# Cross-attention: value products of two key tiles made together at every second step

## The diff under test

Value products are issued at odd steps for the tiles t - 1 and t, and at the last step (12) for tile 12 alone. The ring of exponentials has eight slots, and ScalarE waits for the tile four back in place of three. The value projections of the next batch come one step later, and the last two of them stand together in the last step of a batch.

```diff
+    PROB_RING = 8
...
-        probs = sb("probs2", [P, 6, 2, T])
+        probs = sb("probs2", [P, PROB_RING, 2, T])
...
-                                              probs[0:rows, (slot + j // 2) % 6, j % 2, :], start=first, stop=last)
+                                              probs[0:rows, (slot + j // 2) % PROB_RING, j % 2, :], start=first, stop=last)
...
-                if step >= (N_GROUPS - 1) * K_TILES:
-                    project_values(b, step - (N_GROUPS - 1) * K_TILES)
+                if step > (N_GROUPS - 1) * K_TILES:
+                    project_values(b, step - (N_GROUPS - 1) * K_TILES - 1)
+                if step + 1 == N_GROUPS * K_TILES:
+                    project_values(b, K_TILES - 1)
...
-                    weigh_values(b, g, t)
+                    if t % 2 or t + 1 == K_TILES:
+                        for u in range(t - t % 2, t + 1):
+                            weigh_values(b, g, u)
...
-                    weigh_values(b, g, step)
+                    if step % 2 or step + 1 == K_TILES:
+                        for u in range(step - step % 2, step + 1):
+                            weigh_values(b, g, u)
...
-                        act.wait_ge(pv_done, at(b, N_PV, max(g * K_TILES + t - 2, -b * N_PV)))
+                        act.wait_ge(pv_done, at(b, N_PV, max(g * K_TILES + t - 3, -b * N_PV)))
...
-                if step >= (N_GROUPS - 1) * K_TILES:
-                    copy_values(b, step - (N_GROUPS - 1) * K_TILES)
+                if step > (N_GROUPS - 1) * K_TILES:
+                    copy_values(b, step - (N_GROUPS - 1) * K_TILES - 1)
...
                 if b + 1 < B and g + 1 == N_GROUPS:
+                    copy_values(b + 1, K_TILES - 2)
                     copy_values(b + 1, K_TILES - 1)
```

More of the change, by code:

```diff
@@ L2298, in exponentials @@
                     if pair == 0:
-                        act.wait_ge(pv_done, at(b, N_PV, max(g * K_TILES + t - 2, -b * N_PV)))
+                        act.wait_ge(pv_done, at(b, N_PV, max(g * K_TILES + t - 3, -b * N_PV)))
                     if not b and not g and t == 0:
                         act.wait_ge(rows_out, 32)
-                    nc.scalar.activation(probs[0:n, m % 6, :, :].rearrange("p e t -> p (e t)"), score[pair][0:n, :],
+                    nc.scalar.activation(probs[0:n, m % PROB_RING, :, :].rearrange("p e t -> p (e t)"), score[pair][0:n, :],
                                          ACT.Exp).then_inc(exp_done, 1)
```

## The program it belongs to

```python
def rms_norm(x, g):
    return x * jax.lax.rsqrt(jnp.mean(x * x, axis=-1, keepdims=True) + EPS) * g
def attention(q, k, v, kv_mask=None):
    s = jnp.einsum('bqhd,bkhd->bhqk', q, k) * SCALE
    if kv_mask is not None:
        s = jnp.where(kv_mask[:, None, None, :], s, jnp.float32(-1000000000.0))
    p = jax.nn.softmax(s, axis=-1)
    return jnp.einsum('bhqk,bkhd->bqhd', p, v)
...
img_x = attention(q, k_img, v_img)          # the first 257 context rows
txt_x = attention(q, k, v, kv_mask)         # the other 1344, masked by length
out = (txt_x + img_x).reshape(b, -1, DIM)   # 16 heads of 16
return out @ w_o.T + b_o
```

## The kernel as it stood

| | us |
|---|---|
| median of three runs | 1226.78 (1225.18 to 1228.93) |
| the profiled execution, its own time | 1223.97 |
| its span | 1222.2 |
| TensorE busy, whole span | 1133.4 (93%) |
| TensorE busy from 450 to 930 us | 460.94 of 480 |
| VectorE busy from 450 to 930 us | 337.79 |
| ScalarE busy from 450 to 930 us | 290.71 |
| granted clock of TensorE from 450 to 930 us | 1.00 of full speed |

### Its profile

One profiled execution on the slowest core, in us unless ns is written; L12 is line 12 of the kernel. 1 busy time (PEld: TensorE's weight loads), 2 busy tenths in 40 slices (PEclk: granted clock), 3 DMA queues, 4 the chain that ended last, 5 costly groups with the idle time before them and its releaser, 6 DMA issues.

```text
span 1222.2 us, 20622 instructions
## 1 busy us (share of the span) xinstructions
PE 1133.4 (93%) x7220; PEld 709.9 (58%) x7220; DVE 842.6 (69%) x1619; ACT 572.1 (47%) x1472; POOL 523.4 (43%) x695
## 2 busy tenths in 40 slices
PE   5999999999988679999999999999999999999996
PEld 2555555555556425545554655455445788888885
DVE  4866866866855567765877577756767767767766
ACT  1641641641732425565556555655666333333331
POOL 4754754654644516640566046710001334334343
PEclk9999999999998869999999999999999999999999
DMA  9000000000102493257113831282103333333311
GB/s 354 11 10 1 10 9 1 9 10 1 50 1 46 114 152 62 58 86 115 40 48 67 112 64 40 62 105 42 42 14 97 120 121 112 99 120 111 101 63 44
DMA packets 57362, 83.21 MB, mean 68 GB/s; under 512 B 9416, under 2 KB 34954, under 8 KB 57140
## 3 DMA queue, kind: packets, MB, share of 16 engines
q1 hardware_dynamic: 32564, 62.39, 23.6%
q10 hardware_dynamic: 24704, 19.60, 5.0%
HBM read 70.70 MB, written 11.27 MB: 67 GB/s over the span
## 4 chain that ended last, share of the span: by engine, by line
PE 53%; DVE 8%; ACT 3%; issue 2%; DMA 2%; POOL 0%; SPq 0%; ACTq 0%; POOLq 0%; DVEq 0%
PE outs L1697 8%; PE wide L846 8%; PE wide L1555 7%; PE xscore L1675 6%; PE wide L1641 6%; PE wide L872 4%; DVE mx_part L1937 4%; PE outs L846 4%; PE xturn L846 3%; PE xscore L872 3%; ACT probs L2302 2%; DMA key_parts<-k_parts 1%; DVE k_rest L1910 1%; PE xturn L1659 1%; PE xturn L1714 1%
## 5 line engine op out<-in xcount | busy, mean ns | idle before, releaser
L2302 ACT ACTIVATE probs<-xscore 128x512 f32<-128x512 f32 (+1 forms) x416 | 225.2, 596 | 119.1 <-PE xscore L1675 112.7
L1937 DVE TENSOR_REDUCE mx_part<-wide 128x1 f32<-128x448 f32 x384 | 214.3, 616 | 55.0 <-PE wide L1641 54.7
L1113 POOL TENSOR_TENSOR act_w<-prod,mix_w 128x512 f32<-128x512 f32 x66 | 107.0, 1622 | 183.7 <-DVE prod L1017 183.7
L1675 PE MATMUL xscore<-qTx,kTx 128*128 128x256 bf16 (+1 forms) x832 | 132.9, 276 | 12.1 <-ACT probs L2302 9.0
L1697 PE MATMUL outs<-probs,v 128*32 128x256 f32 (+2 forms) x1792 | 142.4, 392 | 0.1
L1641 PE MATMUL wide<-kTx,qT 128*128 128x448 bf16 (+1 forms) x512 | 126.8, 345 | 16.4 <-DMA kTx<-key_parts 11.0
L598 ACT ACTIVATE probs<-score,negm 128x128 f32<-128x128 f32 (+1 forms) x256 | 104.1, 419 | 60.8 <-DVE negm L391 52.5
L542 POOL TENSOR_TENSOR probs<-probs,rden 128x256 f32<-128x256 f32 (+1 forms) x128 | 103.7, 840 | 59.4 <-DVE rden L407 59.4
L513 POOL TENSOR_TENSOR y_sin<-hT,sin 128x256 f32<-128x256 f32 x80 | 93.6, 1189 | 75.0 <-DVE hT L434 74.1
L1675 PEld LDWEIGHTS xscore<-qTx,kTx 128*128 128x128 bf16 (+1 forms) x832 | 71.5, 99 | 72.8 <-ACT probs L2302 49.0
L1555 PE MATMUL wide<-w_kv,ctxT 128*128 128x256 f32 (+1 forms) x360 | 98.3, 398 | 8.6 <-issue 5.8
(11 more groups left out here) (211 smaller groups left out, 2029.3 us busy)
## 6 DMA issues: line engine op xcount, KB each, us to landing
mix_w<-mix_rows SPq DMA_DIRECT2D x66, 256.0 KB, 3.3
kTx<-key_parts SPq DMA_DIRECT2D x72, 200.1 KB
weights<-in_pairs SPq DMA_DIRECT2D x33, 384.0 KB, 3.0
key_parts<-k_parts ACTq DMA_DIRECT2D x24, 384.0 KB, 3.9
shared<-in_qkv_wT ACTq DMA_DIRECT2D x3, 1024.0 KB, 9.6
ctxT<-in_ctxT SPq DMA_DIRECT2D x3, 896.0 KB, 6.8
kTx<-key_parts SPq DMA_DIRECT2D x24, 104.1 KB, 3.6
kTx<-key_parts SPq DMA_DIRECT2D x24, 96.0 KB
```

The lines of the kernel that those rows point to most:

```text
L1113: self.nc.gpsimd.tensor_tensor(self.act_w[:, par, :], self.prod[:, par, :], self.mix[c][:, slot, :], ALU.mult)\
L1675: mm = nc.tensor.matmul(score[pair][0:n, e * T:(e + 1) * T], kT[:, g * GH + j, t * P:t * P + n], qT[:, g % 2, j, :], start=True, stop=True)
L1937: nc.vector.tensor_reduce(mx_part[:, q, e, c - 1:c] if c else mx[:, q, e, 0:1], max_bank(b, g, i)[:, 0:cols], AX_X, ALU.max).then_inc(mx_r ...
L2302: nc.scalar.activation(probs[0:n, m % 6, :, :].rearrange("p e t -> p (e t)"), score[pair][0:n, :], ACT.Exp).then_inc(exp_done, 1)
```

## Expected

TensorE, busy 461 of 480 us in the cross-attention, was taken to set the pace. 17 us gained less 13 given back made 4 us faster: 1222.5 us, between 1212 and 1233.

## On the chip

| | before | after |
|---|---|---|
| median | 1225.98 us (4 runs) | 1238.91 us (4 runs) |
| span of the profiled execution | 1222.2 us | 1237.9 us |
| TensorE busy, whole span | 1133.4 us | 1124.5 us |
| value products, busy | 142.4 us | 121.8 us |
| copies of the output sums, from the first to the last | 451.50 us | 462.64 us |

A forecast was written before the change was run, and what follows sets the result against it.

The forecast's parts named there:

- The price of a trip: TensorE going from 128-column to 32-column weights and back: 0.10 us in, 0.14 out, 0.24 saved per two key tiles.
- 0.2 us lost per bare pair, some 6 us in all: Steps without preparation, mostly in the last batch: uneven TensorE work with three banks between engines loses 0.2 us, some 6 us.
- 17 us gained there for 72 pairs: First three batches, full of the next batch's preparation: 72 pairs of key tiles each save TensorE time, 17 us gained.
- The quarter's start: TensorE waits for exponentials without the value product that filled the wait: about 0.5 us in some ten quarters, 5 us lost.
- The value projections: At a batch's end two value projections on one bank wait for a copy: 3 x 0.8 = 2 us lost.
- The way to the other side: Second tile's value products drain too: a pair saves only 0.10 us, 7 in all, bunching still costs 13: 1233 us.
- the second term of the sum: The 13 us given back across the cross-attention: bare pairs 6, starts of quarters 5, two projections on one bank 2.
- the first: First term of the sum: 17 us gained in the first three batches by weight-width changes spared on TensorE.

## Looking back

### Why the prediction was wrong

It forecast 1222.5 us, 4 us faster; measured were 1238.91 us against 1225.98, 12.9 us slower.

**The main cause.** Below, a pair is two steps with the value products of both their tiles at the end of the second, and a bare pair one that holds no preparation of the next batch. In a bare pair of the last batch TensorE has 3.11 us of work, VectorE a little more, 3.28 (six maxima), and ScalarE 2.17 (four exponentials, each of which must be done before its bank takes new scores). Only five PSUM banks lie between them, three towards VectorE and two towards ScalarE. Spread evenly, the value products filled the time in which TensorE would have waited for those banks. Put together, they leave a short step in which TensorE waits for both neighbours, and a long one in which both run out of work. This order makes all but 1.3 of the 12.9 us: with every part of the change kept but the pairing, the kernel took 1226.12 us, against 1224.84 for the kernel before measured beside it. With VectorE's maxima taken over half of their columns in both kernels the distance fell from 12.9 to 6.15 us; with half of the exponentials left out as well it turned into 5.25 us gained. Between the first and the last copy of the output sums in the traces, which leaves out the parts that the change doesn't touch, the distance went from 11.14 us lost to 7.32 lost and to 3.26 gained. So 4 to 7 us of the loss hang on VectorE and about 11 on ScalarE, taken in that order; together they are more than the loss, since the trips saved stand against them.

**The price of a trip was right.** The prediction took 0.24 us for going from 128-column weights to the 32-column ones of the value products and back, and held that a second tile in a row would follow without a drain. In the trace the value products of two tiles in a row last 1.01 us where two single ones took 1.14, and with the entry spared a pair saves 0.23 us. Over 96 pairs the busy time of the value products fell from 142.4 to 121.8 us. The kernel came out slower all the same, because the work taken from TensorE came back as its waits.

**The step that failed: "0.2 us lost per bare pair, some 6 us in all".** It looked at each neighbour by itself, found that three banks hold about as much work as the longer gap, and counted one small loss. In the trace of the changed kernel a bare pair of the last batch took 3.88 us where it took 3.45: 0.43 us lost net, twice the 0.2. The pair holds 0.77 us of waits, where it held 0.11, and saves 0.23. The two waits follow each other in one short step, 0.27 us for exponentials in the scores and 0.42 for VectorE in the maxima, and the starved engines start the next pair late. The pair of tiles 2 and 3, with three sets of value products in a row, was not singled out; behind it VectorE idled 1.62 us, and the next double product came 0.99 us later after it than in the kernel before. With pairs in the first three batches only, the kernel took 1229.80 us, so the last batch's 24 pairs cost about 9 us; between the first and the last copy of the output sums its trace gives them 8.4 us. That is 0.35 us a pair, where 0.2 were counted.

**The same step failed in the first three batches.** The prediction counted 17 us gained there for 72 pairs, before some of the 5 us for the quarters' starts, because their steps are full of the next batch's preparation. The pairs' net effect there was 0.7 us lost. In each batch the quarter with a value projection in nearly every step gained 1.19 us of the 1.38 that six trips are worth, and the one after it 0.16 (36.16 to 36.00); the quarter before it, whose later steps are bare, lost 1.15, and the one before that 0.45 (32.18 to 32.63). A high busy share of TensorE over the whole stretch (461 of 480 us) had been read as room for gain in every step. It is an average over full and bare steps, and part of it is waiting inside the groups.

**The quarter's start was about right.** Predicted were 0.5 us in some ten quarters, 5 us. The trace shows 0.42 us at the start of a quarter of batch 1: from the second group of scores to what follows the second tile's value product it takes 3.23 us where it took 3.04, though a trip of 0.23 us is spared. At the start of the last batch it is 3.23 (871.69 to 874.92) against 3.05 (862.24 to 865.29), 0.41 us in the same way. For the other quarters' starts this stays open.

**The value projections were right.** Predicted were 2 us (three times 0.8, rounded down) for two projections on one bank at each batch's end; without the pairing the trace shows 2.0 us, 0.65 a batch, and the time 1.3.

**The way to the other side was named wrongly.** A drain between the two tiles would have made the kernel slow; there was none. The danger was the second term of the sum, which the range gave room for only if the first failed too.

**What stays open.** With the work of both neighbours cut, the pairs and the later projections together gain 5.25 us, where 96 trips less the projections would give about 20 (96 x 0.23 less 2.0). The changed kernel with both cuts still shows TensorE idle for ScalarE by 0.45 us at a quarter's start, and in the last quarter, where nothing stands between two groups of scores, a pair takes 2.47 us in place of 2.22; how the rest divides was not measured. No run cut ScalarE's work alone, so the shares of the two neighbours hold for one order of cutting. Nor was it tried whether a fourth bank for the maxima in the last batch, or pairs in the full quarters alone, would keep the gain.

### What to carry to other kernels

Before bunching work on the engine that sets the pace, write out what its neighbours have in the short and in the long step, and how many banks lie between; where a neighbour has as much to do as the pace-setter (3.3 us against 3.1 here), or frees its banks more slowly than the short step wants them (0.54 us for an exponential, 0.44 for a group of scores that fills two banks here), the work moved was the filler that hid the waits for it. Cost such a change in the barest stretch of the kernel and for all neighbours at once, not with the busy share of the whole. Where a saving per pair is real, the place to try it is in steps that other work fills: here quarter 3 of the first three batches gained 1.2 us each, and the last batch lost 8.4. (Pairs in those quarters alone were not run.)

### What the runs showed of the hardware

The one-row set of value products costs a trip as well: key tile 2 has two sets, one with weights of a single row. In the kernel before, tile 2's weight loads ran thus:

```profile
454.20 0.15 PEld L1697 LDWEIGHTS outs<-probs,v 1*32 1x32 f32 x8 [0.37 <-issue]
...
454.76 0.16 PEld L1697 LDWEIGHTS outs<-probs,v 128*32 128x32 f32 x8 [0.41 <-issue]
```

From the one-row set to the 128-row set it is 0.56 us, as long as a set that is followed by 128-column work (0.57), where in the changed kernel a second 128-row set follows the first after 0.44. So here the step from one row to 128 costs about what the step from 32 columns to 128 does. The Trainium skill (TensorEngine Tiling (Array Packing), Available Configurations) lists the modes by rows as well as by columns; the trace agrees, with 0.56 us against 0.44.

The stretch ahead of the first scores has the same code before and after, and yet in the profiled executions those scores began at 447.86 us before and at 452.69 after. Over the nine kernels the first copy of the output sums, one quarter later, stands between 477.68 and 483.05 us, while a quarter repeats to 0.02 us between batches 1 and 2. So 4.8 of the 15.7 us between the two spans lie ahead of anything that the change reorders. The larger ring is not their reason either: the changed kernel with VectorE's maxima cut has it too, and its first scores began at 446.54 us. Distances between landmarks within the trace, not spans, are what such small terms are read from.
